# The last stage of a graph and expert kernel: GpSimd's program written out, its dummies removed, one wait of ScalarE moved

## The chip, the cores and the metric

The kernel runs on one core of one Trainium2 chip. The metric is the device time of one execution in microseconds, as the median of some runs. Profiles are of one execution each.

## The reference

Input `x` is 32 x 256 tokens of 128 values, `adj` is 32 matrices of 256 x 256. Four layers follow each other, each with a residual sum; only the last is touched here.

```python
x = x + L0_gnn(layernorm(x), adj)      # graph convolution
x = x + L0_ffn(layernorm(x))           # experts chosen per batch element
x = x + L1_gnn(layernorm(x), adj)      # gated graph layer
x = x + L1_ffn(layernorm(x))           # 8 experts, top 2 per token

def L1_ffn(flat, router_w, w1, w2, w3):          # flat: 8192 x 128
    probs = softmax(flat @ router_w.T)
    topk_probs, topk_idx = top_k(probs, 2)
    gates = topk_probs / (sum(topk_probs) + 1e-9), placed at topk_idx
    h = silu(flat @ w1[e].T) * (flat @ w3[e].T)  # 341 wide, for each expert e
    return sum over e of gates[:, e] * (h @ w2[e].T)
```

## The kernel before

There are five engine programs, ordered by semaphores alone. The first three layers go over the 32 batch elements in software pipelines; each step of a pipeline handles several elements at different ages.

The last layer sends each token to its two experts through memory. Tokens are 64 tiles of 128, in two blocks of 32 tiles. VectorE works out for each token two slots in `slots_dram`, sorted by expert. For each tile of tokens ScalarE prepares a row of normalised values, gates and token number (`rows_out`, L710 to L712), and GpSimd sends it to its two slots with two indirect transfers (`dispatch`, L557). The first block is sent during the layer before; the second block, 32 tiles, during the last stage itself, one tile in each even step while the step number n is under 64.

The last stage then goes over 144 tiles of 128 slots (72 per block). Its loop has steps n = 0 to 149, and every engine's program has a function for one step (`ffn1` on ScalarE, VectorE and TensorE). The lags `N_XT, N_H, N_MUL, N_HT, N_Y, N_SC` are 1, 2, 3, 4, 5, 6: step n transposes tile n-1, multiplies tile n-2 by `w1` and `w3`, applies SiLU and product to tile n-3, turns tile n-4, multiplies tile n-5 by `w2` and scatters tile n-6. Within a step the order on each engine is fixed by the program:

- TensorE: down projection of tile n-5 (L1424, six records; it waits for `e_hT`, ScalarE's hhT), transpose of tile n-1 (L1431), three transposes of tile n-4 (L1438), then `w1` and `w3` of tile n-2 (L1446, L1447).
- ScalarE: SiLU of tile n-3 (L795), the gated eviction of tile n-5 into `YS` (L803), the copy of tile n-4 into `hhT` (L809), in even steps under 64 then `rows_out`.
- VectorE: product of tile n-3 (L1187, waits for the SiLU), copy of the transpose of tile n-1 (L1193), then `isk1`, `gate` and `dest` of tile n-1 (L1195, L1200, L1201), and last the index column `scatter_i` of tile n-5 (L1208), which counts `e_dest`.
- GpSimd: `give` scatters tile n-6 from `YS` to `y_dram` with one indirect transfer (L592), `dispatch` sends a tile of the second block (L557, twice).
- SyncE: loads the 128 slots of a tile into `XS`, four tiles ahead; from tile 80 on it also loads the first block's results for the final sum.

On GpSimd each wait ahead of an indirect transfer of this stage is held by a dummy (`held`, L548): it waits, adds two columns of `padd` and counts `p_held`, and the next dummy first waits for that count. The program is a loop four steps deep from step 12 on, so that the values waited for are worked out in registers. ScalarE's eviction waits for three counts: the down projection, the gate of its own tile, and the transfer that last read the same of four `YS` buffers:

```python
act.wait_ge(e_y, m + 1)
act.wait_ge(e_gate, (m + 1) * 2)
if not isinstance(m, int) or m >= 4:
    act.wait_ge(e_sc[v], (m - v) * 4)
```

Of the kernel before, what the change touches and what calls it, by code (L numbers as in the profile page):

```python
# [23 lines left out]
UNROLL = 4  # L24
# [5 lines left out]
def pipeline(eng, count, lag, step, peel=PEEL, until=None, later=None, start=0):  # L30

    whole = count // UNROLL
    for n in range(start, peel):
        step(n, n % UNROLL)
    for first, end, do in ((peel, whole * UNROLL, step),) if until is None else ((peel, until, step), (until, whole * UNROLL, later)):
        with eng.Fori(first // UNROLL, end // UNROLL) as g:
            for u in range(UNROLL):
                do(g * UNROLL + u, u)  # L40
    for n in range(whole * UNROLL, count + lag):
        do(n, n % UNROLL)
# [9 lines left out]
def live(n, lag, count):  # L52

    return not isinstance(n, int) or 0 <= n - lag < count


def reused(eng, done, m, depth, per=1):

    if not isinstance(m, int) or m >= depth:
        eng.wait_ge(done, (m - depth + 1) * per)  # L60


def build(nc, x, adj, W_rel, b_rel, W_root, g_gamma, g_beta, Wr, br, W1, b1, W2, b2, f_gamma, f_beta,
# [3 lines left out]
    ALU = mybir.AluOpType  # L67
# [3 lines left out]
    T = S // P  # L71
    NT = B * T
    E, _, F = W1.shape
    FC = F // P
    K = 2
# [4 lines left out]
    NTB = NT // BLOCKS  # L80
    NGB = NTB * K + E
    NG = BLOCKS * NGB
# [5 lines left out]
    with ctx:  # L88
        def sb(name, shape, dt=F32):
            return ctx.enter_context(nc.sbuf_tensor(name, shape, dt))  # L90
# [4 lines left out]
        def sem(name):  # L95
            return ctx.enter_context(nc.semaphore(name))
# [68 lines left out]
        padd = sb("padd", [P, 2])  # L165
# [139 lines left out]
        d_row = sem("d_row"); d_sc = [sem(f"d_sc{i}") for i in range(4)]  # L305
# [23 lines left out]
        N_XT, N_H, N_MUL, N_HT, N_Y, N_SC = 1, 2, 3, 4, 5, 6  # L329
# [130 lines left out]
        def _(gp):  # L460
# [78 lines left out]
                    gp.tensor_tensor(nb[:, v], q[:, v, 0], nm[:, v], ALU.mult).then_inc(f_nb, 1)  # L539
            pipeline(gp, B, 0, ffn0)  # L540

            def held(done, value, before):


                if not isinstance(before, int) or before > 0:
                    gp.wait_ge(p_held, before)
                gp.wait_ge(done, value)
                gp.tensor_tensor(padd[:, 0:1], padd[:, 1:2], padd[:, 1:2], ALU.add).then_inc(p_held, 1)  # L548


            def dispatch(j, v, before=None):
                if before is None:
                    gp.wait_ge(d_row, j + 1)
                else:
                    held(d_row, j + 1, before)
                for k in range(K):
                    gp.indirect_dma_start(slots_dram, bass.IndirectOffsetOnAxis(ap=dispatch_i[:, v, k:k + 1].bitcast(mybir.dt.uint32), axis=0),  # L557
                                          XR[:, v], None).then_inc(d_sc[v], 16)
# [21 lines left out]
            for n in range(ROUTE, B + LAG4):  # L580
                gnn1(n, n % UNROLL)
                for j in tiles_beside(n):
                    dispatch(j, j % 4)


            def give(n, u, before):
                m = n - N_SC
                if live(n, N_SC, NG):
                    v = (u - N_SC) % 4
                    gp.wait_ge(e_dest, m + 1)  # L590
                    held(e_ys, m + 1, before)
                    gp.indirect_dma_start(y_dram, bass.IndirectOffsetOnAxis(ap=scatter_i[:, v:v + 1].bitcast(mybir.dt.uint32), axis=0),  # L592
                                          YS[:, v], None, bounds_check=K * NT * P - 1, oob_is_err=False).then_inc(e_sc[v], 16)

            def give_and_dispatch(n, u):

                given = max(n - N_SC, 0) if isinstance(n, int) else n - N_SC
                sent = (n + 1) // 2 if isinstance(n, int) else (n - u) // 2 + (u + 1) // 2
                give(n, u, given + sent)
                if u % 2 == 0:  # L600
                    if isinstance(n, int):
                        dispatch(NTB + n // 2, u // 2, max(n - N_SC + 1, 0) + sent)
                    else:
                        dispatch((n - u) // 2 + (NTB + u // 2), u // 2, given + sent + 1)
            pipeline(gp, NG, N_SC, give_and_dispatch, until=2 * NTB, later=lambda n, u: give(n, u, n - N_SC + NTB))

        @block.scalar
        def _(act):
# [180 lines left out]
            def ffn1(n, u):  # L789
                m = n - N_MUL  # L790
                if live(n, N_MUL, NG):
                    v = (u - N_MUL) % 4
                    act.wait_ge(e_h, m + 1)
                    reused(act, e_hh, m, 2)
                    act.activation(sg[:, v % 2], ps[1 + v % 2][:, 0:H], ACT.Silu).then_inc(e_silu, 1)  # L795
                m = n - N_Y
                if live(n, N_Y, NG):
                    v = (u - N_Y) % 4
                    act.wait_ge(e_y, m + 1)
                    act.wait_ge(e_gate, (m + 1) * 2)  # L800
                    if not isinstance(m, int) or m >= 4:
                        act.wait_ge(e_sc[v], (m - v) * 4)
                    act.activation(YS[:, v], ps[6 + v % 2][:, 0:D], ACT.Copy, scale=gate[:, bass.ds(m, 1)]).then_inc(e_ys, 1)  # L803
                m = n - N_HT
                if live(n, N_HT, NG):
                    v = (u - N_HT) % 4
                    act.wait_ge(e_ht, m + 1)
                    reused(act, e_y, m, 2)
                    act.activation(hhT[:, v % 2].rearrange("p c s -> p (c s)"), ps[5][:, 0:HC * P], ACT.Copy).then_inc(e_hT, 1)  # L809

            def ffn1_and_rows(n, u):
                ffn1(n, u)
                if u % 2 == 0:
                    rows_out(NTB + n // 2 if isinstance(n, int) else (n - u) // 2 + (NTB + u // 2), u // 2,
                             NTB // 4 + (n // 4 if isinstance(n, int) else (n - u) // 4))
            pipeline(act, GIVEN, 0, ffn1_and_rows, until=2 * NTB, later=ffn1)

            for_more(act, GIVEN, NG, ffn1)
            for n in range(NG, NG + N_SC):
                ffn1(n, n % UNROLL)  # L820
# [651 lines left out]
```

## Time and profile before

| | us |
|---|---|
| median of 3 runs (896.8 to 902.98) | 897.2 |
| the profiled execution | 899.66 |
| its span, first to last instruction | 897.8 |
| last stage, first eviction into `YS` to last scatter's issue | 521.3 to 870.6 |
| TensorE busy in the span | 748.0 (83%) |
| GpSimd busy in the span | 567.6 (63%) |
| the 176 dummies on `padd`, busy | 38.0 |

Times in rows are microseconds from the start of the span, unless marked ns. Busy means that an instruction of the engine is under way; ends of matrix products are modelled by the profile. PE is TensorE, PEld its weight loads, DVE VectorE, ACT ScalarE, POOL GpSimd, SP SyncE. PEclk is the share of full clock that TensorE was granted.

### The profile page before, as it was taken

To read this page: it belongs to the slowest core of one execution; us is meant where nothing else is said; L and a number is where in the kernel's file an instruction comes from. 1 tells how busy PE (TensorE), PEld (TensorE's weight loads), DVE (VectorE), ACT (ScalarE), POOL (GpSimd) and SP (SyncE) were. 2 spreads that over 40 slices of the span, in tenths; PEclk is the share of its full clock that TensorE was granted. 3 is DMA by queue.
4 is the path that set the end of the run, shared out by engine and by line. 5 is a ranking of instruction groups with operands and counts; after the bars stand their busy time and mean duration, and the time that the engine had idled before them with its cause. 6 is when DMAs were issued, how large, how long until landed. Compare 5 with 4: busy or idle time off the path is not lost.

```text
span 897.8 us, 23379 instructions
## 1 busy us (share of the span) xinstructions
PE 748.0 (83%) x4409; PEld 590.3 (66%) x4410; DVE 550.9 (61%) x2846; ACT 514.1 (57%) x1477; POOL 567.6 (63%) x952
## 2 busy tenths in 40 slices
PE   4899967899996999938872299889889999999960
PEld 3788856799993666626552177666667887878850
DVE  4777756477775688885652755444445566666634
ACT  2566756689984777725744265555554555555530
POOL 6999962477773444406887768888887555555540
PEclk9999988899995899975955599999999999999985
DMA  6986514455570991201211222222222233333329
GB/s 194 281 258 204 164 47 153 142 151 149 147 200 12 271 227 58 61 20 50 84 44 49 67 66 75 74 72 74 69 70 69 58 93 93 105 93 108 89 63 265
DMA packets 135595, 102.61 MB, mean 114 GB/s; under 512 B 13190, under 2 KB 123027, under 8 KB 135416
## 3 DMA queue, kind: packets, MB, share of 16 engines
q1 hardware_dynamic: 122360, 80.80, 31.9%
q0 software_dynamic: 8960, 19.18, 6.5%
q10 hardware_dynamic: 4224, 2.10, 0.8%
q8 instruction: 15, 0.25, 0.1%
q14 instruction: 36, 0.29, 0.1%
HBM read 62.64 MB, written 40.42 MB: 115 GB/s over the span
## 4 chain that ended last, share of the span: by engine, by line
PE 54%; POOL 16%; issue 8%; DMA 7%; DVE 7%; ACT 5%; SPq 1%; POOLq 0%; ACTq 0%; DVEq 0%
PE PS L1424 8%; PE PS L1446 6%; PE PS L1447 6%; POOL slots_dram L557 6%; PE PS L1328 6%; PE PS L1339 6%; PE PS L1392 5%; DMA y_dram<-X0T,scatter_i 4%; PE PS L1438 4%; PE PS L1375 3%; POOL q L488 2%; PE PS L1393 2%; POOL xx L501 2%; POOL rstd L506 2%; PE PS L1431 1%
## 5 line engine op out<-in xcount | busy, mean ns | idle before, releaser
L592 POOL DMA_INDIRECT y_dram<-X0T,scatter_i x144 | 144.4, 1003 | 51.4 <-issue 47.3
L1424 PEld LDWEIGHTS PS<-w2T,X0T 128*128 128x128 f32 (+1 forms) x864 | 112.0, 190 | 62.4 <-issue 56.2
L557 POOL DMA_INDIRECT slots_dram<-X0T,dispatch_i x128 | 126.3, 987 | 35.9 <-issue 28.6
L1187 DVE TENSOR_TENSOR X0T<-PS,X0T 128x341 f32<-128x341 f32 x144 | 73.8, 512 | 119.1 <-ACT X0T L795 115.6
L1424 PE MATMUL PS<-w2T,X0T 128*128 (+1 forms) x864 | 125.0, 281 | 16.7 <-ACT X0T L809 16.4
L795 ACT ACTIVATE X0T<-PS 128x341 f32<-128x341 f32 x144 | 65.5, 455 | 77.8 <-PE PS L1447 77.4
L1446 PE MATMUL PS<-w1T,X0T 128*128 x288 | 107.8, 456 | 0.0
L1447 PE MATMUL PS<-w3T,X0T 128*128 x288 | 107.3, 455 | 0.0
L803 ACT ACTIVATE X0T<-PS,gate 128x128 f32<-128x128 f32 x144 | 53.0, 368 | 92.6 <-PE PS L1424 47.7
L1447 PEld LDWEIGHTS PS<-w3T,X0T 128*128 128x128 f32 x288 | 55.3, 192 | 28.3 <-issue 0.9
L564 POOL TENSOR_TENSOR qc<-qc,half 128x2 f32<-128x2 f32 x32 | 26.6, 832 | 73.2 <-DVE qc L1141 73.1
L1438 PE MATMUL PS<-ident,X0T 128*128 128x128 f32 x432 | 70.5, 272 | 0.0
L548 POOL TENSOR_TENSOR padd<-padd 128x1 f32<-128x1 f32 x176 | 38.0, 216 | 50.8 <-DVE scatter_i L1208 42.6
L809 ACT ACTIVATE X0T<-PS 128x384 f32<-128x384 f32 x144 | 69.6, 483 | 0.6
L1328 PE MATMUL PS<-X0T,W1b 128*128 (+1 forms) x256 | 64.1, 396 | 7.0 <-DMA W2b<-in_L_ffn_W 7.0
L1392 PE MATMUL PS<-Wc,hT 128*128 128x384 f32 x128 | 68.0, 618 | 0.0
L1339 PEld LDWEIGHTS PS<-W2b,gT 128*128 128x128 f32 x512 | 62.2, 192 | 2.6 <-ACT gT L701 0.9
L701 ACT ACTIVATE gT<-PS,b1s 128x256 f32<-128x256 f32 x128 | 52.3, 471 | 18.9 <-PE PS L1328 18.9
L1339 PE MATMUL PS<-W2b,gT 128*128 128x128 f32 x512 | 62.4, 275 | 0.5 <-ACT gT L701 0.5
L1328 PEld LDWEIGHTS PS<-X0T,W1b 128*128 128x128 f32 x256 | 48.4, 199 | 13.4 <-DMA W2b<-in_L_ffn_W 6.2
L1375 PE MATMUL PS<-hrel,AT 128*128 128x128 f32 x256 | 42.4, 318 | 17.7 <-DVE W1b L1144 17.0
L1438 PEld LDWEIGHTS PS<-ident,X0T 128*128 128x128 f32 x432 | 52.2, 141 | 0.3 <-issue 0.3
(252 smaller groups left out, 1782.7 us busy)
## 6 DMA issues: line engine op xcount, KB each, us to landing
slots_dram<-pad_row SPq DMA_DIRECT2D x8, 1188.0 KB, 9.1
X0T<-slots_dram SPq DMA_DIRECT2D x144, 66.0 KB
AJ<-in_adj SPq DMA_DIRECT2D x32, 256.0 KB, 3.7
adjT_dram<-AT SPq DMA_DIRECT2D x32, 256.0 KB, 3.1
W1b<-in_L_ffn_W SPq DMA_DIRECT2D x64, 128.0 KB, 2.1
W2b<-in_L_ffn_W SPq DMA_DIRECT2D x64, 128.0 KB, 2.1
AT<-adjT_dram SPq DMA_DIRECT2D x32, 256.0 KB, 2.8
X<-in_x SPq DMA_DIRECT2D x32, 128.0 KB, 4.0
```

The costliest lines, as they stand in the source:

```text
L557: gp.indirect_dma_start(slots_dram, bass.IndirectOffsetOnAxis(ap=dispatch_i[:, v, k:k + 1].bitcast(mybir.dt.uint32), axis=0), XR[:, v], No ...
L592: gp.indirect_dma_start(y_dram, bass.IndirectOffsetOnAxis(ap=scatter_i[:, v:v + 1].bitcast(mybir.dt.uint32), axis=0), YS[:, v], None, boun ...
L809: act.activation(hhT[:, v % 2].rearrange("p c s -> p (c s)"), ps[5][:, 0:HC * P], ACT.Copy).then_inc(e_hT, 1)
L1187: dve.tensor_tensor(hh[:, v % 2, 0:H], ps[3 + v % 2][:, 0:H], sg[:, v % 2], ALU.mult).then_inc(e_hh, 1)
L1328: last = pe.matmul(ps[(u % 2) * K + k][:, c * S:(c + 1) * S], W1b[:, u, k, c * P:(c + 1) * P], X0T[:, bass.ds(n * S, S)], start=True, stop ...
L1339: last = pe.matmul(ps[4 + v % 2][:, at:at + D], gT[:, v % 2, k, c, t * P:(t + 1) * P], W2b[:, v, k, c], start=(c == 0), stop=(c == FC - 1))
L1375: last = pe.matmul(ps[6][:, t * D:(t + 1) * D], AT[:, v, j, t * P:(t + 1) * P], hrel[:, v % 2, j, 0:D], start=(j == 0), stop=(j == T - 1))
L1392: pe.matmul(pp[:, t, 0:3 * D], turned[:, (u - 1) % 2, t * P:(t + 1) * P], Wc[:].rearrange("p a c -> p (a c)"), start=True, stop=False)
L1424: last = pe.matmul(ps[6 + v % 2][:, 0:D], hhT[0:h, v % 2, c], w2T[0:h, bass.ds(e_of_y, 1), c].rearrange("p o d -> p (o d)"), start=(c == 0 ...
L1438: last = pe.transpose(ps[5][:, c * P:(c + 1) * P], hh[:, v % 2, c * P:(c + 1) * P], ident[:])
L1446: pe.matmul(ps[1 + v % 2][:, 0:H], xsT[:, v % 2], w1T[:, bass.ds(e_of_h, 1)].rearrange("p o h -> p (o h)"), start=True, stop=True)
L1447: pe.matmul(ps[3 + v % 2][:, 0:H], xsT[:, v % 2], w3T[:, bass.ds(e_of_h, 1)].rearrange("p o h -> p (o h)"), start=True, stop=True).then_in ...
```

## The change

GpSimd's program of the last stage is written out for all 150 steps with constants, `held` and its additions on `padd` are removed, and the waits stand at the indirect transfers. `give` no longer waits for `e_dest`; ScalarE's eviction waits for `e_dest` of its tile in place of `e_gate`.

```diff
-            def held(done, value, before):
-                if not isinstance(before, int) or before > 0:
-                    gp.wait_ge(p_held, before)
-                gp.wait_ge(done, value)
-                gp.tensor_tensor(padd[:, 0:1], padd[:, 1:2], padd[:, 1:2], ALU.add).then_inc(p_held, 1)
-            def dispatch(j, v, before=None):
-                if before is None:
-                    gp.wait_ge(d_row, j + 1)
-                else:
-                    held(d_row, j + 1, before)
+            def dispatch(j, v):
+                gp.wait_ge(d_row, j + 1)
                 for k in range(K):
...
-            def give(n, u, before):
+            def give(n, u):
...
-                    gp.wait_ge(e_dest, m + 1)
-                    held(e_ys, m + 1, before)
+                    gp.wait_ge(e_ys, m + 1)
...
             def give_and_dispatch(n, u):
-                given = max(n - N_SC, 0) if isinstance(n, int) else n - N_SC
-                sent = (n + 1) // 2 if isinstance(n, int) else (n - u) // 2 + (u + 1) // 2
-                give(n, u, given + sent)
+                give(n, u)
                 if u % 2 == 0:
-                    if isinstance(n, int):
-                        dispatch(NTB + n // 2, u // 2, max(n - N_SC + 1, 0) + sent)
-                    else:
-                        dispatch((n - u) // 2 + (NTB + u // 2), u // 2, given + sent + 1)
-            pipeline(gp, NG, N_SC, give_and_dispatch, until=2 * NTB, later=lambda n, u: give(n, u, n - N_SC + NTB))
+                    dispatch(NTB + n // 2, u // 2)
+            for n in range(NG + N_SC):
+                (give_and_dispatch if n < 2 * NTB else give)(n, n % UNROLL)
...
                     act.wait_ge(e_y, m + 1)
-                    act.wait_ge(e_gate, (m + 1) * 2)
+                    act.wait_ge(e_dest, m + 1)
```

## Rows read from the trace of the kernel before

**Rows 1.** Windows of the last stage: length, busy us (records) of PE, PEld, DVE, ACT, POOL, then PEclk.

```profile
560.00:580.00 20.00, 18.23 (x108) 13.70 (x106) 10.14 (x47) 9.89 (x31) 17.17 (x27) 1.00 0.24 73
740.00:780.00 40.00, 40.00 (x249) 32.09 (x248) 26.55 (x115) 21.27 (x54) 21.96 (x35) 1.00 0.34 94
```

**Rows 2.** Timeline of GpSimd, one pair of steps: start, duration, line, idle time before.

```profile
560.76 0.20 POOL L548 TENSOR_TENSOR padd<-padd 128x1 f32<-128x1 f32 x1
561.12 1.01 POOL L592 DMA_INDIRECT y_dram<-X0T,scatter_i  x1 [0.16 <-issue]
...
566.19 0.20 POOL L548 TENSOR_TENSOR padd<-padd 128x1 f32<-128x1 f32 x1
```

**Rows 3.** Timeline of one step of the second half, the lines of the ring.

```profile
755.55 0.83 PE L1424 MATMUL PS<-w2T,X0T 128*128 x6
...
756.22 0.28 PE L1431 MATMUL PS<-ident,X0T 128*128 128x128 f32 x1
...
756.65 0.37 ACT L803 ACTIVATE X0T<-PS,gate 128x128 f32<-128x128 f32 x1 [0.44 <-PE PS L1424]
...
756.67 0.28 DVE L1193 COPY X0T<-PS 128x128 f32<-128x128 f32 x1
...
756.91 0.48 ACT L809 ACTIVATE X0T<-PS 128x384 f32<-128x384 f32 x1
...
757.55 0.15 DVE L1208 TENSOR_SCALAR scatter_i<-dest 128x1 int32 x1
...
757.81 0.83 PE L1424 MATMUL PS<-w2T,X0T 128*128 x6
```

**Rows 4.** Timeline of GpSimd before the last stage, sends behind constant waits.

```profile
505.76 0.96 POOL L557 DMA_INDIRECT slots_dram<-X0T,dispatch_i  x1 [0.30 <-issue]
507.02 0.95 POOL L557 DMA_INDIRECT slots_dram<-X0T,dispatch_i  x1 [0.30 <-issue]
```

**Rows 5.** Timeline, two steps in which TensorE waited for ScalarE's hhT.

```profile
678.59 0.48 ACT L809 ACTIVATE X0T<-PS 128x384 f32<-128x384 f32 x1
...
679.36 0.93 PE L1424 MATMUL PS<-w2T,X0T 128*128 x6 [0.56 <-ACT X0T L809]
...
680.12 0.27 PE L1431 MATMUL PS<-ident,X0T 128*128 128x128 f32 x1
...
680.44 0.29 DVE L1193 COPY X0T<-PS 128x128 f32<-128x128 f32 x1 [0.38 <-PE PS L1431]
...
681.38 0.15 DVE L1208 TENSOR_SCALAR scatter_i<-dest 128x1 int32 x1
...
684.08 0.48 ACT L809 ACTIVATE X0T<-PS 128x384 f32<-128x384 f32 x1
...
685.83 0.29 DVE L1193 COPY X0T<-PS 128x128 f32<-128x128 f32 x1 [0.38 <-PE PS L1431]
...
686.71 0.15 DVE L1208 TENSOR_SCALAR scatter_i<-dest 128x1 int32 x1
```

**Rows 6.** Timeline, a step ahead of the loop, where the waits are constants.

```profile
520.45 0.83 PE L1424 MATMUL PS<-w2T,X0T 128*128 x6
...
521.32 0.37 ACT L803 ACTIVATE X0T<-PS,gate 128x128 f32<-128x128 f32 x1 [0.21 <-PE PS L1424]
```

**Rows 7.** Timeline, hhT of step 4 and of step 144.

```profile
519.50 0.49 ACT L809 ACTIVATE X0T<-PS 128x384 f32<-128x384 f32 x1
...
861.45 0.49 ACT L809 ACTIVATE X0T<-PS 128x384 f32<-128x384 f32 x1
```

**Rows 8.** Timeline, a step of the first half after ScalarE prepared a row.

```profile
564.02 0.48 ACT L809 ACTIVATE X0T<-PS 128x384 f32<-128x384 f32 x1
...
565.88 0.28 DVE L1193 COPY X0T<-PS 128x128 f32<-128x128 f32 x1
```

**Rows 9.** Windows of the layer before, columns as in rows 1.

```profile
431.00:437.00 6.00, 4.77 (x26) 2.94 (x24) 4.18 (x25) 6.00 (x23) 4.98 (x8) 1.00 0.31 82
443.00:449.00 6.00, 4.04 (x22) 2.63 (x21) 3.10 (x16) 4.29 (x18) 4.82 (x7) 0.86 0.14 48
```

## The prediction

> **What bounds the kernel now.** I read the windows first, because the busy shares of the whole span mix four stages. The last stage has two halves [rows 1]. While GpSimd still sends rows of the second block (560 to 580 us), TensorE is busy 18.23 of 20 us and shows holes. Later (740 to 780 us) it is busy 40.00 of 40. The chain of waits for the first half runs through GpSimd's indirect transfers, and GpSimd's timeline shows why: from one dummy to the one that begins the next pair of tiles it takes 566.19 - 560.76 = 5.43 us, back to back, for four transfers and three dummies [rows 2]. So GpSimd sets 2.72 us a tile there. In the second half TensorE does: from one tile's down projection to the next 757.81 - 755.55 = 2.26 us [rows 3].
>
> Then I read one step of the loop across all engines, because the last line of the diff moves a wait on ScalarE. The step has a fixed order on each engine, and the reader is to follow one step n in [rows 3]. TensorE: down projection Y (L1424) of tile n-5, then the transpose XT (L1431) of tile n-1. VectorE: the copy of XT (L1193), three short operations, and last of all the index copy scatter_i (L1208) of tile n-5. ScalarE: the gated eviction YS (L803) of tile n-5, then the copy hhT (L809) of tile n-4, for which TensorE's next Y waits. YS starts at 756.65, as soon as Y allows. The scatter_i of the same step starts only at 757.55, 0.90 us later.
>
> **The change part by part.**
>
> Dummies. 176 additions on `padd` go (32 at sends, 144 at gives), and with them the waits on `p_held`. In a stretch where GpSimd issues transfers behind constant waits and has no dummy between them, issue follows issue by 507.02 - 505.76 = 1.26 us [rows 4]. A transfer to `y_dram` takes 1.01 us against 0.96 [rows 2, 4], so I give it 1.31. A pair becomes 2 x 1.26 + 2 x 1.31 = 5.14 us, which is 0.29 less than 5.43. Over the 32 pairs in which rows are sent that is at most 9.3 us, if GpSimd stays the bound. If GpSimd waits for something else it is 0. Behind the very last tile nothing hides the dummy: there its 0.20 us are saved.
>
> Loop written out. GpSimd no longer computes waits in registers or branches. Its pair needs 5.14 us against 6.5 us that a pair of steps takes below, so whatever this saves or costs on GpSimd is hidden there. It would show only if the steps below were shorter than 2.57 us a tile.
>
> GpSimd's own wait for scatter_i goes. A give now waits for YS alone, and behind it in GpSimd's queue stands the next dispatch, for which SyncE's loads of the second block wait. They have slack: the second block is read from step 72 on and the last dispatch is at step 62.
>
> ScalarE's wait. Instead of the gate of tile n-5, written four steps earlier, YS now waits until VectorE has written scatter_i of tile n-5, the last operation of VectorE's step n. Behind YS on ScalarE stands hhT, behind hhT TensorE's next Y, behind that Y the next XT, behind XT VectorE's copy, and behind that the next scatter_i. So the wait closes a ring with one turn a step, and nothing in it runs ahead. TensorE, VectorE and ScalarE no longer overlap along it.
>
> The price of one turn. Two steps in which TensorE stood waiting for hhT show most of the ring at its bare length. The first: hhT 678.59, Y 679.36 (0.77), XT 680.12 (0.76), copy 680.44 (0.32), scatter_i 681.38 (0.94), together 2.79 us. The second: hhT 684.08, scatter_i 686.71, together 2.63 [rows 5]. The first has the longer way from hhT to the copy (1.85 against 1.75). The two are two steps apart in a loop written out four steps deep, so that one of them may hold the end of the loop; I count one long step in four: (2.79 + 3 x 2.63) / 4 = 2.67 us. Two links are not in the trace of before, since nobody on ScalarE waits for scatter_i. scatter_i itself takes 0.15. After it, ScalarE has to get YS going: where its waits are constants, YS starts 521.32 - 520.45 - 0.83 = 0.04 us after Y's end; where they are computed in the loop, 756.65 - 755.55 - 0.83 = 0.27 [rows 3, 6]. The new wait stands between these (one wait comes behind it, not two), so from scatter_i to YS lies between 0.19 and 0.42 us, and I take 0.30. YS to hhT is 756.91 - 756.65 = 0.26 [rows 3]. One turn is 2.67 + 0.30 + 0.27 = 3.24 us. From the other half the same follows: YS moved from 0.90 before scatter_i to 0.30 after it is 1.20 later, hhT then starts at 758.11 instead of 756.91, and Y 0.70 later (1.78 from hhT to the copy, below, less 0.32 and 0.76) at 758.81, 3.26 us after 755.55.
>
> The sum. The ring holds from hhT of step 4 (519.50) to hhT of step 144 (861.45), after which no XT is left: 140 turns in 341.95 us now, 2.44 each [rows 7]. At 3.24 they take 453.6 us, 111.7 more. After the even steps of the first half ScalarE also prepares a row behind hhT; its SiLU then comes later and so does VectorE's multiply, which stands ahead of the copy. There the copy starts 565.88 - 564.02 = 1.86 us after hhT [rows 8], where the mean of the steps above is 1.78: 0.08 us in about 30 steps, 2.4 us. If the cover by XT were gone, no more than 0.11 a step. With 0.2 off at the end the change costs 113.9 us. The profiled execution took 899.66 us for a span of 897.8; it would take 1014. It lies 2.5 us above the median of 897.2, so the forecast for the median is 897.2 + 113.9 = 1011 us.
>
> The bounds. All links at their shortest: 2.63 + 0.19 + 0.26 = 3.08 us, 431 us in all, 89 more than now: 986. All at their longest: 2.79 + 0.42 + 0.27 = 3.48, 487 us, 145 and 3 more: 1045.
>
> **The rivals.**
>
> TensorE's clock falls. It would work 2.26 of 3.24 us and stand idle for about 1 us each step. For this: between 443 and 449 us, with 4.04 of 6 us busy and the holes grown, the granted clock averages 0.86. Against it: between 431 and 437 us, with 4.77 of 6 us busy, it stays 1.00 [rows 9], and so it does with the holes of the first half [rows 1]. At the lower level (1.2 of 2.4 GHz) TensorE's step is 2 x 2.26 = 4.52 us and becomes the bound. If a third of the turns ran so, that is 140 / 3 x 1.28 = 60 us more: 1071. If all did, 1190.
> The Trainium skill ("TensorE: Matmul & The Clock Gate", section "A second HAM failure mode: psum-queue depth-cycling") tells of a kernel whose short idle spells between groups of matmuls made the clock swing between its two levels. By that rule the time would be that of this rival; the rows of 431 to 437 us speak against it and no run here has such holes in every step of a long stage.
>
> The wait costs nothing, and the dummies were the price: faster. This holds if scatter_i ends before YS could start anyway, 1.10 us after Y. Then the first half goes at 5.14 us a pair and 9.3 + 0.2 us are saved: 888. It decides at the moment at which scatter_i stands within the step; now it ends 1.05 us after YS has started [rows 3], and its copy can't begin before XT, 0.67 to 0.76 us after Y [rows 3, 5]. Only if VectorE ran a step ahead could it hold, and the copy of step n waits for XT of step n.
>
> Nothing changes: GpSimd's written-out program loses elsewhere what the dummies cost, and the wait is met. That gives 897, and needs the same early scatter_i.
>
> **How the numbers follow.** The ring 0.80, the clock 0.10, the free wait 0.06, nothing 0.04. The forecast is the ring's 1011. The range takes in its bounds, 986 to 1045, with some 6 us below for the spread of the runs (896.8 to 902.98), and reaches up to the clock's 1071 as far as 1062: 980 to 1062. A measurement of this kernel can tell about 1 per cent from no change. Slower by more: ring and clock, 0.90. Within: 0.04. Faster by more: 0.06.
>
> **What would show each step right or wrong.** In the profile after, YS (L803 moved up by the removed lines) waits for VectorE's scatter_i about once per tile, where before it waited for TensorE. The steps are equally long, about 3.2 us, in both halves, so the border between them is gone. TensorE's windows of the second half fall from busy throughout to a share of 70 to 80 per cent (2.26 of 3.24 us, and some for ends that the profile models), at a granted clock of 1.00. VectorE's copy waits for XT. GpSimd waits in every step and no longer bounds the first half. The prediction is wrong if YS still waits for Y, if the step is under 2.9 or over 3.6 us, or if the granted clock leaves 1.00 for long stretches of the stage.

## The result and the profile after

The median is 1035.63 us over 5 runs (1028.1 to 1037.1), beside 902.98 over 5 runs of the kernel before (896.8 to 913.69). The ratio is 1.1487 with a 95% interval of 1.1438 to 1.1536. Ratios here and below are of fast runs alone, so that the run of 913.69 us, a slow one, isn't in this one. In the two profiled executions the difference is 1028.1 - 899.66 = 128.4 us, and so it is between their spans (1026.2 and 897.8).

I look first at where these 128 us lie. The rows of the kernel after that answer to [rows 7] are hhT of step 4 and of step 144 in ScalarE's timeline (here L791; all lines of the last stage have moved up):

```profile
518.85 0.49 ACT L791 ACTIVATE X0T<-PS 128x384 f32<-128x384 f32 x1
...
988.80 0.48 ACT L791 ACTIVATE X0T<-PS 128x384 f32<-128x384 f32 x1
```

The 140 turns between them take 469.95 us instead of 341.95: 128.0 of the 128.4 us lie here, 3.357 us a turn against 2.44. Ahead of it the kernel is 0.65 us earlier, behind it 1.08 us later.

The windows that answer to [rows 1], with the same columns (length, busy time of PE, PEld, DVE, ACT, POOL, then PEclk):

```profile
560.00:580.00 20.00, 14.76 (x84) 10.48 (x83) 7.65 (x35) 8.26 (x27) 11.56 (x12) 1.00 0.20 59
740.00:780.00 40.00, 30.51 (x171) 21.64 (x170) 16.47 (x75) 13.13 (x36) 11.78 (x12) 1.00 0.15 40
```

TensorE was busy in 91% of the first window and all of the second; now it is busy in 74% and 76%, so the border between the halves of the stage is gone. No engine is busy throughout any more, and the granted clock is 1.00. A stage in which no engine is full and every engine waits fits a ring; the waits and the timeline have to show it.

ScalarE's waits between 540 and 960 us name the link that is new (who waits, for whom: total us, times, longest):

```profile
ACT X0T L785 <- DVE scatter_i L1190: 142.9, 62, 2.5
ACT X0T L785 <- issue: 125.6, 62, 2.1
```

YS (L785) waits in every one of these 124 steps, half of them put down to VectorE's index scatter_i and half to "issue", time for which the profile shows nothing that the engine waited for. The timeline shows that the second half isn't another cause: YS follows the index there just as it does in the first, and over all 140 turns it starts 0.23 to 0.44 us after the index has started. Two turns of the second half, the lines of the ring, to be held against [rows 3]:

```profile
800.40 0.37 ACT L785 ACTIVATE X0T<-PS,gate 128x128 f32<-128x128 f32 x1 [2.44 <-DVE scatter_i L1190]
800.67 0.48 ACT L791 ACTIVATE X0T<-PS 128x384 f32<-128x384 f32 x1
801.43 0.93 PE L1406 MATMUL PS<-w2T,X0T 128*128 x6 [1.01 <-ACT X0T L791]
...
802.20 0.28 PE L1413 MATMUL PS<-ident,X0T 128*128 128x128 f32 x1
802.51 0.29 DVE L1175 COPY X0T<-PS 128x128 f32<-128x128 f32 x1 [0.38 <-PE PS L1413]
803.47 0.15 DVE L1190 TENSOR_SCALAR scatter_i<-dest 128x1 int32 x1
803.88 0.37 ACT L785 ACTIVATE X0T<-PS,gate 128x128 f32<-128x128 f32 x1 [2.38 <-DVE scatter_i L1190]
804.15 0.48 ACT L791 ACTIVATE X0T<-PS 128x384 f32<-128x384 f32 x1
804.82 0.93 PE L1406 MATMUL PS<-w2T,X0T 128*128 x6 [0.87 <-ACT X0T L791]
...
805.59 0.27 PE L1413 MATMUL PS<-ident,X0T 128*128 128x128 f32 x1
805.90 0.29 DVE L1175 COPY X0T<-PS 128x128 f32<-128x128 f32 x1 [0.38 <-PE PS L1413]
806.79 0.15 DVE L1190 TENSOR_SCALAR scatter_i<-dest 128x1 int32 x1
807.11 0.37 ACT L785 ACTIVATE X0T<-PS,gate 128x128 f32<-128x128 f32 x1 [2.13 <-issue]
807.38 0.48 ACT L791 ACTIVATE X0T<-PS 128x384 f32<-128x384 f32 x1
```

The reader is to follow the chain downwards: YS, hhT, Y, XT, copy, index, YS. Each line begins after the one above it. The brackets of Y, the copy and the second YS name the line above; the last YS has "issue" in its place, with the same lag behind the index. In [rows 3] YS stood 0.90 us ahead of the index of its step; here it stands 0.41 and 0.32 behind it. The turns are 3.48 and 3.23 us long.

The links, as means over the 140 turns of the starts in this timeline:

| link | us | forecast |
|---|---|---|
| hhT to Y | 0.722 | |
| Y to XT | 0.766 | |
| XT to copy | 0.334 | |
| copy to index | 0.902 | |
| these four, hhT to index | 2.724 | 2.67, and 0.02 for the row preparation |
| index to YS | 0.367 | 0.30 |
| YS to hhT | 0.266 | 0.27 |
| one turn | 3.357 | 3.26 |

The first eight of these turns lie ahead of the loop and take 3.07 us in the mean; the other 132 take 3.374. Over the four places of the loop body the turns of steps 64 to 75, in which ScalarE prepares no row and VectorE adds up no result, are 3.48, 3.22, 3.22 and 3.53 us: two long and two short. A turn ahead of the loop, where the waits are constants, is shorter than any of them; its rows answer to [rows 6]:

```profile
528.05 0.48 ACT L791 ACTIVATE X0T<-PS 128x384 f32<-128x384 f32 x1
...
529.80 0.29 DVE L1175 COPY X0T<-PS 128x128 f32<-128x128 f32 x1 [0.38 <-PE PS L1413]
...
530.46 0.15 DVE L1190 TENSOR_SCALAR scatter_i<-dest 128x1 int32<-128x1 f32 x1
...
530.70 0.37 ACT L785 ACTIVATE X0T<-PS,gate 128x128 f32<-128x128 f32 x1 [1.82 <-DVE scatter_i L1190]
530.96 0.48 ACT L791 ACTIVATE X0T<-PS 128x384 f32<-128x384 f32 x1
```

It takes 2.91 us: the index follows the copy by 0.66 and YS follows the index by 0.24.

GpSimd, once bound of the first half, now waits. Its timeline, to be held against [rows 2]:

```profile
606.31 0.96 POOL L545 DMA_INDIRECT slots_dram<-X0T,dispatch_i  x1 [1.97 <-ACT dispatch_i L694]
607.58 0.95 POOL L545 DMA_INDIRECT slots_dram<-X0T,dispatch_i  x1 [0.30 <-issue]
608.84 1.00 POOL L579 DMA_INDIRECT y_dram<-X0T,scatter_i  x1 [0.30 <-issue]
610.14 0.99 POOL L579 DMA_INDIRECT y_dram<-X0T,scatter_i  x1 [0.30 <-issue]
```

The issues follow each other by 1.27, 1.26 and 1.30 us, as the prediction took them from the constant waits, and then GpSimd stands until ScalarE has the next tile.

### The profile page after: what moved, and what is told of

It reads as the page before. It is cut to its first block and busy times, and to the rows that moved or that the text cites. A ratio compares the mean times of both kernels' runs of the same rounds, so it can differ in the third digit from the quotient of the medians.

```text
span 1026.2 us, 22604 instructions
## 1 busy us (share of the span) xinstructions
PE 774.4 (75%) x4409; PEld 585.9 (57%) x4410; DVE 561.0 (55%) x2846; ACT 501.2 (49%) x1477; POOL 526.7 (51%) x776
## 5 line engine op out<-in xcount | busy, mean ns | idle before, releaser
L579 POOL DMA_INDIRECT y_dram<-X0T,scatter_i x144 | 142.2, 987 | 215.4 <-ACT X0T L785 199.8
L1406 PE MATMUL PS<-w2T,X0T 128*128 (+1 forms) x864 | 134.2, 292 | 119.1 <-ACT X0T L791 119.1
L1406 PEld LDWEIGHTS PS<-w2T,X0T 128*128 128x128 f32 (+1 forms) x864 | 107.8, 191 | 195.3 <-issue 194.9
L785 ACT ACTIVATE X0T<-PS,gate 128x128 f32<-128x128 f32 x144 | 53.1, 368 | 303.8 <-DVE scatter_i L1190 159.6
L791 ACT ACTIVATE X0T<-PS 128x384 f32<-128x384 f32 x144 | 69.6, 484 | 0.0
L1175 DVE COPY X0T<-PS 128x128 f32<-128x128 f32 x144 | 41.6, 289 | 45.5 <-PE PS L1413 45.5
## 6 DMA issues: line engine op xcount, KB each, us to landing
W1b<-in_L_ffn_W SPq DMA_DIRECT2D x64, 128.0 KB, 2.1
W2b<-in_L_ffn_W SPq DMA_DIRECT2D x64, 128.0 KB, 2.1
X<-in_x SPq DMA_DIRECT2D x32, 128.0 KB, 4.1
```

Source lines behind the costliest of these rows:

```text
L1406: last = pe.matmul(ps[6 + v % 2][:, 0:D], hhT[0:h, v % 2, c], w2T[0:h, bass.ds(e_of_y, 1), c].rearrange("p o d -> p (o d)"), start=(c == 0 ...
```

## The experiments

The theory is the ring: all of the loss comes from the place at which the index stands in VectorE's step, since YS now waits for it. Against it stand: GpSimd's written-out program or its missing dummies do it; any further wait on ScalarE would do it; TensorE's clock does it. All seven kernels compute the whole reference. The first four were timed against the kernel before at a median of 900.17 us, the last three at 901.48.

### GpSimd's part alone

The kernel after, with ScalarE and the scatter waiting as before:

```diff
-                    gp.wait_ge(e_ys, m + 1)
+                    gp.wait_ge(e_dest, m + 1)
+                    gp.wait_ge(e_ys, m + 1)
...
-                    act.wait_ge(e_dest, m + 1)
+                    act.wait_ge(e_gate, (m + 1) * 2)
```

> GpSimd's part of the change alone: its program written out, no dummies, but ScalarE's eviction waits for the gate as before and the give waits for the index and the eviction. If the ring (eviction behind the index that VectorE writes last in its step) is the whole loss, the loss is gone: first half 5.14 us a pair instead of 5.43, second half 2.26 us a tile, ratio to before about 0.99. If GpSimd's written-out program with waits at its transfers is what costs, the ratio stays near 1.15.

Measured: 891.55 us, ratio 0.9904 (0.9872 to 0.9936). GpSimd's timeline:

```profile
564.32 0.96 POOL L545 DMA_INDIRECT slots_dram<-X0T,dispatch_i  x1 [0.30 <-issue]
565.58 1.00 POOL L580 DMA_INDIRECT y_dram<-X0T,scatter_i  x1 [0.30 <-issue]
...
569.45 0.95 POOL L545 DMA_INDIRECT slots_dram<-X0T,dispatch_i  x1 [0.30 <-issue]
```

A pair takes 569.45 - 564.32 = 5.13 us instead of 5.43, and the issues still stand back to back: GpSimd bounds the first half here too, at a lower price. The profile shows that the gain lies there: from hhT of step 12 to hhT of step 64 it takes 131.6 us, where the kernel before takes 141.0, and from step 80 to step 144 both take 145.4. So GpSimd's part is no loss, it is a gain of 1%.

### ScalarE's wait alone

The kernel before, with its dummies and its loop, and one line changed:

```diff
-                    act.wait_ge(e_gate, (m + 1) * 2)
+                    act.wait_ge(e_dest, m + 1)
```

> ScalarE's wait alone: the kernel before, with the eviction waiting for the index in place of the gate; GpSimd keeps its loop and its dummies. Ring: the whole loss is here, steps of 3.36 us in both halves, ratio 1.14 to 1.15, and the dummies are hidden. If GpSimd's part is what costs: ratio 1.00.

Measured: 1028.43 us, ratio 1.1444 (1.1405 to 1.1483), with a mean turn of 3.355 us. The interval overlaps that of the whole change (1.1438 to 1.1536), and the turn is the same. One line carries the whole loss; the dummies, which this kernel still has, are hidden behind the longer turn.

### The index at the head of VectorE's step

The kernel after, with the same wait on ScalarE, but VectorE writes the index first in its step instead of last:

```diff
             def ffn1(n, u):
+                m = n - N_Y
+                if live(n, N_Y, NG):
...
+                    dve.tensor_scalar(scatter_i[:, v:v + 1], dest[:, bass.ds(m, 1)], 1.0, None, ALU.mult).then_inc(e_dest, 1)
                 m = n - N_MUL
...
-                m = n - N_Y
-                if live(n, N_Y, NG):
...
-                    dve.tensor_scalar(scatter_i[:, v:v + 1], dest[:, bass.ds(m, 1)], 1.0, None, ALU.mult).then_inc(e_dest, 1)
```

> The changed kernel with one move: VectorE writes the index of tile n-5 first in its step instead of last; the eviction still waits for it. Ring: the wait is met before the down projection is done, the ring is open, first half 5.14 us a pair, second half 2.26 us a tile, ratio to before about 0.99. If it is the wait as such (a third semaphore, or one from VectorE) or GpSimd's part: the ratio stays near 1.15.

Measured: 893.33 us, ratio 0.9935 (0.9907 to 0.9963). Its timeline, index (L1170) and YS (L785) of two steps:

```profile
761.31 0.43 DVE L1204 TENSOR_TENSOR AJ<-AJ,X 128x256 f32<-128x256 f32 x1
...
761.94 0.15 DVE L1170 TENSOR_SCALAR scatter_i<-dest 128x1 int32 x1 [0.21 <-issue]
...
762.37 0.37 ACT L785 ACTIVATE X0T<-PS,gate 128x128 f32<-128x128 f32 x1 [0.70 <-DVE scatter_i L1170]
...
763.51 0.15 DVE L1170 TENSOR_SCALAR scatter_i<-dest 128x1 int32 x1
...
764.53 0.37 ACT L785 ACTIVATE X0T<-PS,gate 128x128 f32<-128x128 f32 x1 [0.65 <-PE PS L1406]
```

The index waits for no copy of its step any more, so nothing closes. In the second step it stands 1.02 us ahead of YS, which waits for TensorE's Y. In the first step YS still waits for the index, which here stands behind VectorE's additions for the final sum (L1204); from step 84 on that comes back in one step of four, and the turn that ends in it takes 2.64 us, where it takes 2.36 with GpSimd's part alone. So a remnant of the wait's price is left: from step 80 to step 144, 148.8 us instead of 145.4. Of the 15% that the same wait cost, the medians of the two (893.33 and 891.55, with overlapping intervals) show no more than that, and the gain of GpSimd's part has come out. This is nearly the condition of the prediction's rival "the wait costs nothing", made true.

### The ring with constants

The kernel after, with ScalarE's and VectorE's programs of the last stage written out as GpSimd's is; the ring stays closed:

```diff
-            pipeline(act, GIVEN, 0, ffn1_and_rows, until=2 * NTB, later=ffn1)
-            for_more(act, GIVEN, NG, ffn1)
-            for n in range(NG, NG + N_SC):
-                ffn1(n, n % UNROLL)
+            for n in range(NG + N_SC):
+                (ffn1_and_rows if n < 2 * NTB else ffn1)(n, n % UNROLL)
...
-            pipeline(dve, GIVEN, 0, ffn1)
+            for n in range(GIVEN):
+                ffn1(n, n % UNROLL)
...
-            for_more(dve, GIVEN + 4, NG, ffn1_and_sum)
+            for n in range(GIVEN + 4, NG):
+                ffn1_and_sum(n, n % UNROLL)
```

> The changed kernel, ring closed, with ScalarE's and VectorE's programs of the last stage written out too, so that their waits and addresses are constants. If the ring's turn of 3.36 us holds register arithmetic (as the first steps, written out already, suggest with 2.95 us), copy to index falls from 0.90 to about 0.65 us and index to eviction from 0.37 to 0.24, a turn to 2.98, 53 us less in all, ratio to before about 1.09. If these links are plain latencies of the engines, nothing moves: 1.15.

Measured: 973.32 us, ratio 1.0822 (1.0791 to 1.0853). One turn of its timeline (copy L1172, index L1187):

```profile
762.62 0.48 ACT L791 ACTIVATE X0T<-PS 128x384 f32<-128x384 f32 x1
...
763.39 0.93 PE L1405 MATMUL PS<-w2T,X0T 128*128 x6 [0.48 <-ACT X0T L791]
...
764.16 0.28 PE L1412 MATMUL PS<-ident,X0T 128*128 128x128 f32 x1
764.47 0.29 DVE L1172 COPY X0T<-PS 128x128 f32<-128x128 f32 x1 [0.47 <-PE PS L1412]
765.12 0.15 DVE L1187 TENSOR_SCALAR scatter_i<-dest 128x1 int32<-128x1 f32 x1
765.35 0.37 ACT L785 ACTIVATE X0T<-PS,gate 128x128 f32<-128x128 f32 x1 [1.90 <-issue]
765.62 0.48 ACT L791 ACTIVATE X0T<-PS 128x384 f32<-128x384 f32 x1
```

The turn is 3.00 us here, 2.973 in the mean. Two links have become shorter: copy to index from 0.902 to 0.655 and index to YS from 0.367 to 0.238, together 0.376 of the 0.384 us by which the turn fell; hhT to Y (0.720), Y to XT (0.766), XT to copy (0.326) and YS to hhT (0.268) are as they were. So 0.38 us of each turn were the working out of waits and addresses in registers, and the loops, on the two engines whose instructions stand in those two links. TensorE's program stayed a loop in this run, and hhT to Y is still 0.77 us at two places of its body and 0.67 at the other two; so 2.973 isn't the ring without any loop. A loop's branch comes once in four steps. In steps 64 to 75 of the kernel after, copy to index is 0.88 to 0.98 us and index to YS 0.33 to 0.43, so at the shortest places too the first is 0.22 and the second 0.09 longer than here: 0.31 of the 0.40 us that a turn of the loop loses (3.374 to 2.971 from step 12 on) come in every step, and a branch at the end of the body doesn't explain them. The Trainium skill ("Advanced Engine Details and Errata", section "Control Flow Timing") gives a compare-and-branch about 108 ns. That would be, as an estimate, 2 x 0.108 / 4 = 0.05 us a turn for two loops four steps deep, were it all on the ring, and the 0.09 that don't come in every step leave room for it. No run here shows a branch by itself.

### The index right behind the copy

A dose between last and first: the kernel after, with the index ahead of the three short operations on `isk1`, `gate` and `dest`, but still behind the copy (`gate` and `dest` move with `isk1`):

```diff
                     dve.tensor_copy(xsT[:, v % 2], ps[0][:, 0:P]).then_inc(e_xT, 1)
-
-                    dve.tensor_scalar(isk1[:, v], XS[:, v, D + 2:D + 3], etab[:, bass.ds(m, 1)], None, ALU.is_equal).then_inc(e_is, 1)
...
                 m = n - N_Y
                 if live(n, N_Y, NG):
...
                     dve.tensor_scalar(scatter_i[:, v:v + 1], dest[:, bass.ds(m, 1)], 1.0, None, ALU.mult).then_inc(e_dest, 1)
+                m = n - N_XT
+                if live(n, N_XT, NG):
+                    v = (u - N_XT) % 4
+                    dve.tensor_scalar(isk1[:, v], XS[:, v, D + 2:D + 3], etab[:, bass.ds(m, 1)], None, ALU.is_equal).then_inc(e_is, 1)
...
```

> A dose between the changed kernel and the index written first: VectorE writes the index right behind the copy of the transpose, ahead of its three short operations. Ring: the transpose and the copy stay in it, only the way from copy to index shrinks, from 0.90 us to the 0.25 to 0.30 that the next operation behind the copy takes. A turn of 2.70 to 2.76 us, above TensorE's 2.26 and GpSimd's 2.57, so still a ring: 140 x 0.63 = 88 us less than the changed kernel, ratio to before 1.04 to 1.05. If the loss is all or nothing (the ring is open as soon as the index isn't last): 0.99.

Measured: 937.89 us, ratio 1.0404 (1.0344 to 1.0465). Its window of the second half:

```profile
740.00:780.00 40.00, 37.45 (x210) 26.80 (x210) 24.20 (x98) 17.65 (x45) 15.48 (x15) 1.00 0.28 78
```

The end of the ring in two turns of its timeline (copy L1175, index L1182):

```profile
760.29 0.29 DVE L1175 COPY X0T<-PS 128x128 f32<-128x128 f32 x1 [0.33 <-PE PS L1415]
...
760.59 0.15 DVE L1182 TENSOR_SCALAR scatter_i<-dest 128x1 int32 x1
...
761.00 0.37 ACT L785 ACTIVATE X0T<-PS,gate 128x128 f32<-128x128 f32 x1 [1.67 <-DVE scatter_i L1182]
...
763.24 0.15 DVE L1182 TENSOR_SCALAR scatter_i<-dest 128x1 int32 x1
...
763.56 0.37 ACT L785 ACTIVATE X0T<-PS,gate 128x128 f32<-128x128 f32 x1 [1.34 <-DVE scatter_i L1182]
```

GpSimd scatters 15 tiles in 40 us (the count of POOL), and the mean turn is 2.697 us. The ring is still closed, since the index still stands behind the copy; it is shorter by the operations that were moved out of it: 0.244 us from copy to index in the mean, where it was 0.902, and the other links as in the kernel after. Time falls with the place of the index, from last (1.149) over this one (1.040) to first (0.994).

### GpSimd written out, its dummies kept

The kernel before, with GpSimd's loop alone written out:

```diff
-            pipeline(gp, NG, N_SC, give_and_dispatch, until=2 * NTB, later=lambda n, u: give(n, u, n - N_SC + NTB))
+            for n in range(NG + N_SC):
+                if n < 2 * NTB:
+                    give_and_dispatch(n, n % UNROLL)
+                else:
+                    give(n, n % UNROLL, n - N_SC + NTB)
```

> The kernel before with GpSimd's program written out, but its dummies and their waits kept, as constants. If the gain of GpSimd's part alone (ratio 0.990) is that of the dummies, a pair of the first half stays at 5.43 us and the ratio is 1.00. If it is that of the loop and its registers, the pair falls towards 5.14 us and the ratio is 0.99.

Measured: 900.9 us, ratio 0.999 (0.9954 to 1.0026). GpSimd's timeline, from the dummy that begins one pair to that of the next:

```profile
562.67 0.20 POOL L548 TENSOR_TENSOR padd<-padd 128x1 f32<-128x1 f32 x1
563.03 1.01 POOL L592 DMA_INDIRECT y_dram<-X0T,scatter_i  x1 [0.16 <-issue]
...
568.10 0.20 POOL L548 TENSOR_TENSOR padd<-padd 128x1 f32<-128x1 f32 x1
```

The pair is 568.10 - 562.67 = 5.43 us, the same as [rows 2] with the loop. So the gain of GpSimd's part is the dummies', and the loop written out is worth nothing there.

### The ring open, everything written out

The version that the others point to: GpSimd's part alone (the first experiment), with ScalarE and VectorE written out by the edit of the fourth.

> GpSimd's part alone (ring open, eviction behind the gate) with ScalarE's and VectorE's programs written out as well. With the ring closed this took 53 us off. Outside a ring register arithmetic is hidden: the first half stays at GpSimd's 5.14 us a pair, the second at TensorE's 2.26 us a tile, ratio as without it, 0.99. If it was on the path in the open kernel too, some 0.1 us a step would show: 0.97 to 0.98.

Measured: 888.42 us, ratio 0.9877 (0.9827 to 0.9927), the lowest median of all. Its window of the second half:

```profile
740.00:780.00 40.00, 40.00 (x248) 32.62 (x247) 24.44 (x116) 23.29 (x54) 17.48 (x18) 1.00 0.38 104
```

TensorE is busy throughout, as in [rows 1]. The interval overlaps that of GpSimd's part alone (0.9872 to 0.9936): what took 0.38 us off every turn of the ring gives little or nothing where TensorE or GpSimd is the bound. In the two profiled executions this one is 7.0 us shorter, but 5.5 of these lie ahead of step 4, where the programs are the same; from step 4 to step 144 it is 331.2 us against 332.6. Whether the edit gives anything is left open; 0.3% lies within the intervals.

## Why the prediction was right, and where it was not

**What bounds the kernel.** Right for both halves. GpSimd's price in the first half decides what its part gains (5.43 to 5.13 us a pair, and 1%), and TensorE's in the second, where nothing of GpSimd's part shows.

**The dummies.** The 5.14 us a pair from [rows 2, 4] came out as 5.13. The forecast gave at most 9.3 us and 0.2 at the end, if GpSimd stays the bound; alone the part gains 900.17 - 891.55 = 8.6 us. In the changed kernel GpSimd isn't the bound, and the forecast counted only the 0.2; that the wait alone costs as much as the whole change bears that out.

**The loop written out.** Forecast at nothing; the run with the dummies kept shows 0.999.

**The ring.** The mechanism held in each link: YS follows the index in every step, the turns of both halves are alike but for their place in the loop body and the row preparation, moving only the index to the head of the step ends the loss but for a remnant, and moving it part of the way ends most of it. The forecast of 3.2 us a step, TensorE at 70 to 80% (74 and 76), and the granted clock of 1.00 are in the profile.

**The size of a turn.** This step failed in two terms. From the index to YS the prediction took 0.30 us between 0.19 and 0.42, since one wait comes behind the new one, not two. Measured is 0.367: 0.33 at the short places of the loop body and 0.41 to 0.43 at the long ones, the upper bound. At those the reason given for leaving that bound did not hold. From hhT to the index it counted one long step in four from two rows [rows 5]; there are two (2.80 and 2.83 us against 2.63, steps 64 to 75), and the mean is 2.724, with 2.69 forecast. In us over 140 turns the first term is 0.067 x 140 = 9.4 and the second 5, together, less 0.6 for YS to hhT, the 14 by which the 128.0 us of these turns exceed the 114.1 forecast. The run with constants shows where the first comes from: written out, index to YS is 0.238. Of the second it shows a half. The long steps are longer from copy to index, which constants end, but also by 0.10 from hhT to Y, which they leave, since TensorE's loop stays; what makes that link longer at two places is open. The prediction saw the effect in [rows 3, 6] and put its value in the middle, where the loop's own rows stood at one end. It also counted all 140 turns as turns of the loop; the first eight aren't, and their 3.07 us cover a part of the miss by luck.

**The row preparation.** In steps 12 to 63 XT to the copy takes 0.41 to 0.42 us in the even steps and 0.31 in the odd ones. The 0.10 between them is a little over the 0.08 forecast and under the 0.11 that was given as its limit.

**The rivals.** "The clock falls": TensorE stands idle for 0.87 to 1.01 us in each turn of the rows above, and the windows at 560 and 740 us have a granted clock of 1.00, the upper of its two levels. The Trainium skill ("TensorE: Matmul & The Clock Gate", section "A second HAM failure mode: psum-queue depth-cycling") tells of a kernel in which short idle spells between groups of matmuls made the clock swing. Taken as a rule for this stage, that would have given the 1071 us of that rival; the granted clock of 1.00 does not agree with it. "The wait costs nothing" needed the index ahead of YS, and is what happens in most steps once it is put there. "Nothing changes" is out with the interval.

**From profile to median.** Forecast 1011 us, measured 1035.63. Of the 24.6 between them 14.5 are the turn and the ends (128.4 against 113.9 in the profiled executions). The other 10 come from the executions that are compared: the median of before is 902.98 with two runs more, 5.8 above the one from which the forecast starts, and the profiled execution of after lies 7.5 us below its median where that of before lies 3.3 below.

## What to carry to other kernels

Before a wait is moved, write down what the awaited instruction itself stands behind in its engine's order: if that leads back to the waiting engine within the same step, the loop is a ring, and its price is the sum of its links, however idle the engines are. Moving the awaited instruction to the head of its step was worth as much here as taking the wait away, within the spread of the runs (893.33 and 891.55 us). Size the links of a ring that is a loop from rows of that loop at each place of its body, not from the steps written ahead of it.

## What the runs showed of the hardware

In a ring that no engine fills, working out waits and addresses in registers on ScalarE and VectorE, loops included, took 0.38 us of 3.36 (3.357 a turn in loops, 2.973 written out, TensorE in its loop both times); on GpSimd, whose indirect transfers stood back to back, the same change of form took nothing (5.43 us a pair both ways). Within one loop body, steps of the same instructions differed by 0.31 us with their place (3.22 to 3.53, steps 64 to 75). And TensorE, idle for about a quarter of each turn over some 470 us, kept a granted clock of 1.00 in both windows shown, and in every other stretch of 40 us of it.
